# Scaling the recurrent weights of an LSTM by row and block instead of by one power of two for the whole matrix

### Which function is being tuned?

```python
xW = einsum('ntd,dg->ntg', x, Wx) + b
def step(carry, xw_t):
    prev_h, prev_c = carry
    a = xw_t + prev_h @ Wh
    i, f, o = (sigmoid(a[:, n*256:(n+1)*256]) for n in range(3))
    g = tanh(a[:, 768:])
    next_c = f * prev_c + i * g
    next_h = o * tanh(next_c)
    return (next_h, next_c), next_h
_, hs = scan(step, (h0, zeros), swapaxes(xW, 0, 1))
return x + swapaxes(hs, 0, 1)
```

### Which lines change?

Each partition, and on it each of the two blocks of 128 rows of Wh, gets a power of two of its own, from the maximum of that row alone. wh_hi and wh_lo are divided by it and h is multiplied by it, so that the product has the fixed scale 2^22 and the scale of the injected projection is a constant. The two small matmuls that carried the maximum over the partitions and the steps that followed move to the general path, which scales Wh again. Block 0 is scaled as soon as its own two pieces are reduced; step 1 waits for the parts of wh_hi one by one. ScalarE takes over one cast of x, VectorE does its two subtractions for x_lo ahead of its second cast of Wx, TensorE's warm-up has 3 matmuls instead of 20 and the bridge ahead of step 1 has 12 instead of 3 and 8; the first products are ordered by block. On GpSimd the cast of x comes after the splitting of h0. The renewal of h_hat is two ScalarE instructions instead of one.

```diff
-WARM_UP = 20
-BRIDGE = (3, 8)
+WARM_UP = 3
+BRIDGE = (3, 12)
 TOP_BANK = 1
 
 H_SCALE = 2.0 ** 14
 W_TOP = 2.0 ** 14
 W_LEAST = 2.0 ** -20
+W_LIMIT = 255.0
+H_BASE = 2.0 ** 8
+ROW_SCALE = W_TOP * H_BASE
 EXPONENT = 0x7F800000
 TOLERANCE = 2.0 ** -19
-DELTA_LIMIT = 2.0 ** -10 * H_SCALE
+DELTA_LIMIT = 2.0 ** -12 * H_BASE
...
-W_PIECES = 2 * BLOCKS
-CUT_BY_DVE = 2
...
-FIRST_PRODUCTS = [(0, tile) for tile in range(5)] + [(1, 0), (1, 1), (1, 2), (0, 5), (1, 3), (0, 6), (1, 4), (0, 7), (1, 5), (1, 6), (1, 7)]
+FIRST_PRODUCTS = [(k, tile) for k in range(BLOCKS) for tile in range(REGIONS)]
...
             for k in range(BLOCKS):
                 rest_wx(k)
+            pool.wait_ge(s_small, 16)
+            for k in range(BLOCKS):
+                part = slice(k * ROWS, (k + 1) * ROWS)
+                pool.wait_ge(s_scale[k], 3)
+                nc.gpsimd.tensor_scalar(h0_scaled[:, part], h0_sb[:, part], w_unscale[:, k:k + 1], None, ALU.mult).then_inc(s_h0, 1)
+            pool.wait_ge(s_h0, 2)
+            nc.gpsimd.tensor_copy(h0_parts[:, 0], h0_scaled[:, :]).then_inc(s_h0, 1)
+            pool.wait_ge(s_h0, 3)
+            nc.gpsimd.tensor_tensor(h0_rest[:, :], h0_scaled[:, :], h0_parts[:, 0], ALU.subtract).then_inc(s_h0, 1)
+            pool.wait_ge(s_h0, 4)
+            nc.gpsimd.tensor_copy(h0_parts[:, 1], h0_rest[:, :]).then_inc(s_h0, 1)
+            pool.wait_ge(s_h0, 5)
+            nc.gpsimd.tensor_tensor(h0_parts[:, 2], h0_rest[:, :], h0_parts[:, 1], ALU.subtract).then_inc(s_h0, 1)
             pool.wait_ge(s_x[0], 16)
             nc.gpsimd.tensor_copy(x_hi[:, 1, places(0)], x_sb[:, places(0), 1]).then_inc(s_xhi[0][1], 1)
...
-            pool.wait_ge(s_small, 16)
-            pool.wait_ge(s_scale, 5)
-            nc.gpsimd.tensor_scalar(h0_scaled[:, :], h0_sb[:, :], w_unscale[:, 0:1], None, ALU.mult).then_inc(s_h0, 1)
...
                     act.wait_ge(s_h[m], s.h_count)
-                nc.scalar.activation(h_hat[:, s.place, :, ROWS:ROWS + COLS], h_f32[s.sweep % 2][:, s.place], ACT.Copy,
-                                     scale=H_SCALE).then_inc(s_hat, 1)
-
-            def run(steps):
+                    nc.scalar.activation(own(h_hat[:, s.place], m), h_f32[s.sweep % 2][:, s.place, m], ACT.Copy,
+                                         scale=h_scale[:, m:m + 1]).then_inc(s_hat, 1)
...
-                        nc.scalar.activation(eye_scaled[:, :], eye_sb[:, :], ACT.Copy, scale=full_scale[:, 0:1]).then_inc(s_eye, 1)
+                        nc.scalar.activation(eye_scaled[:, :], eye_sb[:, :], ACT.Copy, scale=ROW_SCALE).then_inc(s_eye, 1)
...
             act.wait_ge(s_x[1], 16)
-            nc.scalar.activation(x_hi[:, 1, places(1)], x_sb[:, places(1), 1], ACT.Copy).then_inc(s_xhi[1][1], 1)
+            for k in range(BLOCKS):
+                nc.scalar.activation(x_hi[:, k, places(1)], x_sb[:, places(1), k], ACT.Copy).then_inc(s_xhi[1][k], 1)
...
-            act.wait_ge(s_scale, 3)
-            nc.scalar.activation(wh_hi[:, 1, CUT_BY_DVE:], wh_raw[:, 1, CUT_BY_DVE:], ACT.Copy, scale=w_scale[:, 0:1]).then_inc(s_whi["act"], 1)
-            act.wait_ge(s_scale, 6)
-            act.reg_load(unscale, un_scale[0:1, 0:1].bitcast(I32))
-
-            run(MAIN[1:])
+            act.wait_ge(s_scale[1], 2)
+            nc.scalar.activation(wh_hi[:, 1, gate_blocks(0)], wh_raw[:, 1, gate_blocks(0)], ACT.Copy, scale=w_scale[:, 1:2]).then_inc(s_whi["act"], 1)
+            run(MAIN[1:], 1.0 / ROW_SCALE)
...
                 for s in steps:
                     t = s.t
                     pe.wait_ge(s_hi[0], t)
+                    if t == 1:
+                        pe.wait_ge(s_whi["dve"], 1)
                     recur(s, IFG0, 0)
                     pe.wait_ge(s_hi[1], t)
+                    if t == 1:
+                        pe.wait_ge(s_whi["act"], 1)
                     recur(s, IFG0, 1).then_inc(s_ifg[0], 1)
                     recur(s, IFG1, 0)
+                    if t == 1:
+                        pe.wait_ge(s_whi["dve"], BLOCKS)
                     recur(s, IFG1, 1).then_inc(s_ifg[1], 1)
...
-            coarse_copied(pe, (0, TOP_BANK), WHOLE)
-            keep_warm(BRIDGE[0])
-            pe.wait_ge(s_eye_in, 16)
-            pe.wait_ge(s_wmax, W_PIECES + 3)
-            nc.tensor.matmul(psum[0:1, TOP_BANK, 0:P], top_half(row_pow2)[:, 0:1], top_half(eye_sb)[:, 0:P], start=True, stop=True,
-                             skip_group_check=True).then_inc(s_row, 1)
-            pe.wait_ge(s_row_max, 1)
-            nc.tensor.matmul(psum[:, TOP_BANK, P:P + 1], ones[0:1, 0:P], top_half(top_pow2)[:, 0:1], start=True, stop=True,
-                             skip_group_check=True).then_inc(s_all_max, 1)
+            coarse_copied(pe, (0,), WHOLE)
             keep_warm(BRIDGE[1])
             pe.wait_ge(s_eye_coarse, 1)
             inject(MAIN[1])
             pe.wait_ge(s_zero, 5)
-            pe.wait_ge(s_whi["dve"], BLOCKS)
-            pe.wait_ge(s_whi["act"], 1)
             run(MAIN[1:])
...
-                nc.vector.scalar_tensor_tensor(own(h_hat[:, s.place], m), sig_o[:, m], H_SCALE, tanh_c[:, m],
+                if s.t == 0:
+                    dve.wait_ge(s_scale[m], 1)
+                nc.vector.scalar_tensor_tensor(own(h_hat[:, s.place], m), sig_o[:, m], h_scale[:, m:m + 1], tanh_c[:, m],
...
-            dve.wait_ge(s_x[1], 16)
-            nc.vector.tensor_copy(x_hi[:, 0, places(1)], x_sb[:, places(1), 0]).then_inc(s_xhi[1][0], 1)
+            rest_x(1, 0)
+            rest_x(1, 1)
             dve.wait_ge(s_wx[1], 16)
             nc.vector.tensor_copy(wx_hi[:, 1, gate_blocks(0)], wx_raw[:, 1, gate_blocks(0)]).then_inc(s_wxhi["dve"], 1)
+            dve.wait_ge(s_eye_in, 16)
+            nc.vector.tensor_scalar(eye_coarse[:, :], eye_sb[:, :], ROW_SCALE, None, ALU.mult).then_inc(s_eye_coarse, 1)
 
             def largest(k, part):
 
                 dve.wait_ge(s_wh[k][part], 16)
-                at = 2 * k + part
-                nc.vector.tensor_reduce(w_max_of[:, at:at + 1], wh_raw[:, k, gate_blocks(part)].rearrange("p r n -> p (r n)"),
-                                        AX_X, ALU.max, apply_absolute_value=True).then_inc(s_wmax, 1)
+                nc.vector.tensor_reduce(w_max_of[:, k, part:part + 1], wh_raw[:, k, gate_blocks(part)].rearrange("p r n -> p (r n)"),
+                                        AX_X, ALU.max, apply_absolute_value=True).then_inc(s_wmax[k], 1)
+            def powers(k):
+                one = slice(k, k + 1)
+                dve.wait_ge(s_floor, 1)
+                dve.wait_ge(s_wmax[k], W_PIECES)
+                nc.vector.tensor_reduce(w_max[:, one], w_max_of[:, k], AX_X, ALU.max).then_inc(s_wmax[k], 1)
+                dve.wait_ge(s_wmax[k], W_PIECES + 1)
+                nc.vector.tensor_scalar(row_pow2[:, one].bitcast(I32), w_max[:, one].bitcast(I32), EXPONENT, None,
+                                        ALU.bitwise_and).then_inc(s_pow2[k], 1)
+                dve.wait_ge(s_pow2[k], 1)
+                nc.vector.reciprocal(row_inv[:, one], row_pow2[:, one]).then_inc(s_pow2[k], 1)
+                nc.vector.tensor_scalar(h_scale[:, one], row_pow2[:, one], H_BASE, None, ALU.mult).then_inc(s_scale[k], 1)
+                dve.wait_ge(s_pow2[k], 2)
+                nc.vector.tensor_scalar(w_scale[:, one], row_inv[:, one], W_TOP, None, ALU.mult).then_inc(s_scale[k], 1)
+            def unscale(k):
+                nc.vector.tensor_scalar(w_unscale[:, k:k + 1], row_pow2[:, k:k + 1], 1.0 / W_TOP, None, ALU.mult).then_inc(s_scale[k], 1)
+            def scale_wh(k, regions):
+                dve.wait_ge(s_scale[k], 2)
+                nc.vector.tensor_scalar(wh_hi[:, k, regions], wh_raw[:, k, regions], w_scale[:, k:k + 1], None,
+                                        ALU.mult).then_inc(s_whi["dve"], 1)
 
             def first_c(m):
 
@@ -890,42 +955,25 @@
                 dve.wait_ge(s_tanh_g[m], 1)
                 nc.vector.tensor_tensor(own(c, m), sig_if[:, m, 0], tanh_g[:, m], ALU.mult).then_inc(s_c[m], 1)
 
-            rest_x(1, 0)
-            rest_x(1, 1)
             largest(0, 0)
             largest(0, 1)
-            largest(1, 0)
+            powers(0)
+            unscale(0)
+            scale_wh(0, slice(0, REGIONS))
             dve.wait_ge(s_zero, 5)
             first_c(0)
-            largest(1, 1)
-            dve.wait_ge(s_wmax, W_PIECES + 1)
-            nc.vector.tensor_reduce(w_max[:, :], w_max_of[:, :], AX_X, ALU.max).then_inc(s_wmax, 1)
-            dve.wait_ge(s_wmax, W_PIECES + 2)
-            nc.vector.tensor_scalar(row_pow2[:, :].bitcast(I32), w_max[:, :].bitcast(I32), EXPONENT, None,
-                                    ALU.bitwise_and).then_inc(s_wmax, 1)
+            largest(1, 0)
             first_c(1)
-            dve.wait_ge(s_row, 1)
-            nc.vector.tensor_reduce(top_pow2[:, :], psum[0:1, TOP_BANK, 0:P], AX_X, ALU.max).then_inc(s_row_max, 1)
             dve.wait_ge(s_bias, 16)
             copy_coarse(3, FEW)
```

(111 more changed lines are left out.)

### Where does the old version spend its time?

How to read it: one execution, slowest core, us unless ns; L and a number is a source line. 1 busy time by engine, 2 the same in 40 slices (tenths; PEclk the granted TensorE clock), 3 DMA queues, 4 the chain that set the end, 5 groups by cost and what they waited for, 6 DMA issues and landing times.

```text
span 156.6 us, 6281 instructions; the slowest of 8 cores (153.9 to 156.6 us)
## 1 busy us (share of the span) xinstructions
PE 144.8 (92%) x2454; PEld 121.5 (78%) x2454; DVE 110.8 (71%) x563; ACT 91.1 (58%) x434; POOL 16.9 (11%) x33
## 2 busy tenths in 40 slices
PE   6269978989999999999999999999999999999992
PEld 2025634657878777789899999999999999999981
DVE  1139678999899887775876676576667767776686
ACT  3020768777877867765746555565565554554542
POOL 6056150000000000000000000000012122121120
PEclk9969999999999999999999999999999999999998
DMA  3899300000000000000000000000000102002010
GB/s 65 158 271 205 141 0 6 2 0 4 0 4 2 0 4 0 4 2 4 0 6 4 0 4 4 0 4 8 0 4 4 57 0 72 6 0 73 4 67 19
DMA packets 2340, 4.74 MB, mean 30 GB/s; under 512 B 512, under 2 KB 896, under 8 KB 2304
## 3 DMA queue, kind: packets, MB, share of 16 engines
q1 hardware_dynamic: 2304, 4.27, 10.4%
HBM read 3.22 MB, written 1.05 MB: 27 GB/s over the span
## 4 chain that ended last, share of the span: by engine, by line
PE 84%; DVE 8%; issue 5%; ACT 2%; DVEq 0%
PE psum L615 38%; PE psum L603 20%; PE psum L534 18%; PE psum L527 7%; DVE xw_coarse L732 2%; PE psum L558 1%; DVE prod L813 1%; DVE prod L808 1%; ACT sig_if L463 1%; ACT tanh_c L472 1%; DVE x_lo L737 1%; DVE c L818 1%; DVE h_hat L767 1%; DVE ones L725 0%; PE psum L708 0%
## 5 line engine op out<-in xcount | busy, mean ns | idle before, releaser
L615 PE MATMUL psum<-h_hat,wh_hi 128*128 128x64 f16 x848 | 53.7, 193 | 1.0 <-DVE h_hat L767 1.0
L463 ACT ACTIVATE sig_if<-psum 128x128 f32<-128x128 f32 x106 | 29.8, 281 | 32.1 <-PE psum L615 31.9
L615 PEld LDWEIGHTS psum<-h_hat,wh_hi 128*128 128x128 f16 x848 | 38.9, 97 | 2.3 <-DVE h_hat L767 1.8
L615 PE MATMUL psum<-h_hat,wh_lo 128*128 128x64 f16 x544 | 40.1, 192 | 0.0
L808 DVE TENSOR_TENSOR prod<-sig_if,c 128x64 f32<-128x64 f32 x104 | 23.2, 223 | 22.7 <-ACT sig_if L463 22.7
L603 PE MATMUL psum<-xw_hi,eye_scaled 128*128 128x192 f32 (+1 forms) x102 | 32.9, 324 | 0.7 <-ACT tanh_g L465 0.7
L472 ACT ACTIVATE tanh_c<-c 128x64 f32<-128x64 f32 x104 | 20.9, 248 | 16.4 <-DVE c L818 16.4
L615 PEld LDWEIGHTS psum<-h_hat,wh_lo 128*128 128x128 f16 x544 | 29.3, 97 | 0.0
L603 PE MATMUL psum<-xw_lo,eye_scaled 128*128 128x192 f32 (+1 forms) x102 | 27.8, 273 | 0.0
L465 ACT ACTIVATE tanh_g<-psum 128x64 f32<-128x64 f32 x106 | 24.4, 230 | 0.0
L813 DVE TENSOR_TENSOR prod<-sig_if,tanh_g 128x64 f32<-128x64 f32 x106 | 23.1, 218 | 0.0
(11 more groups left out here) (84 smaller groups left out, 169.2 us busy)
## 6 DMA issues: line engine op xcount, KB each, us to landing
wx_raw<-Wx SPq DMA_DIRECT2D x2, 512.0 KB, 8.0
x_sb<-x SPq DMA_DIRECT2D x2, 512.0 KB, 8.8
wh_raw<-Wh SPq DMA_DIRECT2D x4, 256.0 KB, 8.9
y<-y_sb SPq DMA_DIRECT2D x3, 256.0 KB, 2.7
y<-y_sb SPq DMA_DIRECT2D x1, 192.0 KB, 2.2
eye_sb<-eye SPq DMA_DIRECT2D x1, 64.0 KB, 7.2
y<-y_sb SPq DMA_DIRECT2D x1, 64.0 KB, 2.2
bias_sb<-bias SPq DMA_DIRECT2D x1, 4.0 KB, 8.1
```

What stands on the lines that cost most here:

```text
L463: nc.scalar.activation(sig_if[:, m].rearrange("p f c -> p (f c)"), gate_psum(s, m)[:, 0:2 * COLS], ACT.Sigmoid, scale=unscale).then_inc(s_ ...
L615: done = nc.tensor.matmul(gate_psum(s, bank)[:, at * COLS:(at + 1) * COLS], weights[:, k, r], state[:, k, first:first + COLS], start=False ...
```

### How long did it take before?

| | us |
|---|---|
| median of 3 runs | 159.45 (158.39 to 159.67) |
| the profiled execution's own time | 158.38 |
| its span, slowest core (core 4) | 156.6 |
| spans of the 8 cores | 153.9 to 156.6 |
| TensorE busy (matmuls) | 144.8 (92%) |
| VectorE busy | 110.8 (71%) |
| ScalarE busy | 91.1 (58%) |
| GpSimd busy | 16.9 (11%) |

### What was expected?

Ahead of step 1 the landing of Wh and then VectorE's unbroken work, not TensorE, were taken as the limit. First gates about 1.0 us earlier, less 0.1 us for GpSimd's cast, gave 158.5 us, range 157.5 to 159.5.

### Did it help?

Slower: a run takes 2.5% more time than it did.

| | before | after |
|---|---|---|
| median of 4 runs, us | 159.12 (158.39 to 159.67) | 163.20 (162.79 to 169.16) |
| ratio to the kernel before | 1 | 1.0252, 95% interval 1.0196 to 1.0307 |
| profiled execution, its own time, us | 158.38 | 162.81 |
| span of the slowest core, us | 156.6 (core 4) | 161.0 (core 5) |

The change made the kernel 2.5% slower; the prediction was 158.5 us. (Every ratio here leaves out executions like the highest one, 169.16 us, in which two cores of one die ran at a granted clock of 0.81; the medians and ranges count them.)

What follows compares the result with a forecast made beforehand.

Steps and rivals of the forecast that it cites:

- The stretch ahead of step 1: Ahead of step 1: VectorE's links after Wh lands end with block 1's products near 22.05 us, first gates about 1.0 us earlier.
- The last reduction and powers of block 1: VectorE ahead of step 1: expected after the coarse copies at 19.9 us, done by 21.2 us.
- busy without a break: VectorE ahead of step 1: expected to work continuously from the landing of Wh at 15.11 us.
- After step 1 the recurrence is the same chain as before, so what is saved ahead of it should stay saved: Steps after step 1: chain unchanged, so the gain of about 1.0 us ahead of it is kept.
- I give back 0.1 us: Step 1: GpSimd's cast of x now falls there and may slow VectorE, costing 0.1 us.
- The later sweeps gain only short ScalarE instructions off the path: Later sweeps: the only addition is short ScalarE instructions off the path, with no time added.
- The way to the other side: Around step 1: TensorE idles, half clock costs about 1.5 us; with slower h_hat 160.5 us; chance of over 1% slower 0.09.
- The scale operands: VectorE's h_hat: per-partition scales slow each a little more, counted with the clock loss towards 160.5 us.
- The chance given to slower, 0.09: Whole kernel: slower by over 1% at 0.09, against 0.65 within 1% and 0.26 faster by over 1%.
- the 1.0 us that was to be gained: Ahead of step 1: first gates come about 1.0 us earlier than before.

### Why was the prediction wrong?

The kernel got 2.5% slower because the change gave the VectorE instruction that ends every step an operand with one value per partition. That scalar_tensor_tensor multiplies by the scale and writes h_hat or delta, 128x64. With a constant it takes 218 to 225 ns, with the per-partition operand 278 to 284. There are two of them per step, one behind the other, between tanh_c and the next matmuls, in each of 53 steps. Put into the kernel before, with nothing else changed, this operand alone took the time from 159.2 to 164.25 us (ratio 1.0288). Taken out of the changed kernel alone, it brought 163.2 us back to 159.59 (1.0032).

Point by point:

- **The stretch ahead of step 1** was forecast link by link: products of block 1 at 22.05 us, about 1.0 us gained. They started at 21.91, and on the slowest core step 1's sig_o moved from 23.90 to 22.74 us. The mechanism was right and the links came out nearly as forecast; that the end agrees within 0.14 us is in part luck. The last reduction and powers of block 1 got 1.3 us where their own terms (0.64 and 0.75) make 1.4 and 1.5 was measured. VectorE wasn't busy without a break either: it waited 0.48 us for the second piece of Wh, until 15.62, but had reduced the first before. The gain is real, with a reserve on its size: how early a core comes to step 1 depends also on when Wh lands there, and that differs between cores and executions. Over the eight cores step 1 came at 22.9 us on average before the change and at 21.1 after it. In later executions of kernels with the new order the slowest core had step 1 anywhere from 22.80 to 24.10 us, and with the old order once at 25.02.
- **"After step 1 the recurrence is the same chain as before, so what is saved ahead of it should stay saved"** is the step that failed. The chain has the same instructions, but two of them got a new kind of operand. A delta step rose from 2.41 to 2.53 us, and steps 1 to 53 from 128.95 to 134.11 us on a core at full clock. Of these 5.2 us the operand alone makes 4.7 (133.65 us in the old kernel with it).
- **"I give back 0.1 us"** for GpSimd's cast of x, which now falls into step 1, named the right collision. With the per-partition operand in place steps 1 to 5 took 9.81 us in the changed kernel and 9.72 in the old one with the operand, 0.1 more; with the constant back in place the cast's new position cost 0.4 us there (9.73 us, and 9.30 with the cast back in its old place).
- **"The later sweeps gain only short ScalarE instructions off the path"** was right about ScalarE and wrong by "only". The 40 renewals of 332 ns instead of 20 of 293 cost nothing: with one instruction again, steps 19 to 36 took 45.08 us, exactly as with two. But 66 instructions of VectorE for delta and 40 for h_hat had been lengthened too.
- **The way to the other side** named both things that happened, and weighed them wrongly. The clock fell on the slowest core (0.55 at 22 to 24 us), as forecast, but cost 0.4 us where 1.5 was reckoned (in two other profiled executions one core did lose 1.3 to 1.4 us so). The scale operands, put beside it as a little more for h_hat, 0.5 us by the sum, were the main cause at 4.7, and delta wasn't counted. The chance given to slower, 0.09, was too small for a cost that comes back with every step and had not been priced.
- **TensorE's 92% busy** is no sign that VectorE is off the path. Before the change the windows give TensorE 50.00 of the 50.00 us between 100 and 150 us, and yet 0.12 us more on VectorE made each of these steps 0.12 us longer. The wait of sig_if for TensorE's products of delta, 0.89 us and then 1.00, is the sign that these products end the step, and they start only when delta is written.

A price could have been had from the trace of the kernel before. Its groups have the same kind of instruction at other lengths, with a constant and with a per-partition scale:

```profile
L935 DVE SCALAR_TENSOR_TENSOR agrees<-c,c_met 128x128 bf16<-128x128 f32 x1 | 0.3, 291 | 0.1
L746 DVE SCALAR_TENSOR_TENSOR wh_lo<-wh_raw,w_scale,wh_hi 128x256 f16<-128x256 f32 x8 | 3.8, 478 | 0.0
```

With a constant it took 218 ns for 64 columns and 291 for 128 (the comparisons at the end, which write bfloat16; two of the four took 282 to 283). That is 1.0 to 1.14 ns per column, and an estimate of 410 to 437 ns for 256. With w_scale per partition the making of wh_lo took 478 ns for 256 columns, 41 to 68 more. Even 40 ns, times two, times 53, are 4 us by this estimate, four times the gain that was being summed. Measured were 60 ns, which would make 6.4 us if every step were lengthened by both; 4.7 were added, since from step 15 to step 24 the time didn't change and before that only a part of it showed.

ScalarE shows such a price as well: its scaling of eye, 128x128, took 388 ns with a per-partition scale and 297 with the constant that the change gave it. The Trainium skill, in ScalarE: Activation LUTs, section What ACT_TABLE_LOAD costs, says that each per-partition pointer operand adds about 93 ns to an ACTIVATE; the trace's 91 agrees.

Of the 1.0 us that was to be gained, nothing was left even with the constant back in place. By the timelines three losses eat it. GpSimd's cast of x held up a VectorE sum by the 0.4 us named above; that the kernel's time falls when the cast is moved back isn't shown (ratio 1.0010 after 1.0032, each known to about 0.004). On cores whose clock fell, steps 1 to 5 took 0.3 to 0.7 us more than on the others. And the last step took 2.81 us in the two kernels with the constant instead of 2.46, which is no cost of the operand, since the old kernel with the operand has 2.59; the changed kernel has both, 2.93. There VectorE sits idle for 0.46 us ahead of a reduction of delta in the step before; what it waits for stays open, and no run was made for it:

```profile
147.35 0.72 DVE L801 TENSOR_REDUCE delta_max<-delta 128x1 f32<-128x544 f16 x1 [0.46 <-DVE delta L793]
```

A fourth loss, ahead of step 1, was in no sum. The change makes eye_coarse, a VectorE instruction of 128x128, ahead of the reductions of Wh. On five of eight cores it took 0.21 to 0.23 us. On the other three GpSimd had begun its subtraction for wx_lo before it, and it took 1.42 to 2.45 us. Core 7, with the other of the two latest step 1 (22.75 us), is one of them:

```profile
12.67 2.38 POOL L413 TENSOR_TENSOR wx_lo<-wx_raw,wx_hi 128x1024 fp32r<-128x1024 f32 x1 [2.42 <-DVE wx_hi L917]
13.71 1.42 DVE L919 TENSOR_SCALAR eye_coarse<-eye_sb 128x128 bf16<-128x128 f32 x1 [1.11 <-DMA eye_sb<-eye]
15.05 1.26 DVE L924 TENSOR_REDUCE w_max_of<-wh_raw 128x1 f32<-128x512 f32 x2
```

The reductions follow without a wait for Wh, so up to 1.2 us of the gain may lie here on such a core; no run has eye_coarse in another place.

### What carries over to other kernels?

A change that turns a constant into a per-partition value changes the price of every instruction that reads it. Before summing what is saved once, ahead of a loop, list the instructions inside the loop whose operands the diff touches, price them from rows that have both kinds, and multiply by the steps. That product is an upper estimate, since a step that something else ends doesn't grow: here 60 ns, two per step, over 53 steps make 6.4 us, of which 4.7 appeared, and they outweighed the 1.2 us saved ahead by four to one. In a recurrence, judge what is on the path by the chain from one step to the next, not by which engine is busy all the time.

### What did the runs show of the hardware that was not expected?

- A scalar_tensor_tensor of VectorE at 128x64, float32 to float16, takes 59 to 60 ns longer with a per-partition scalar from memory than with a constant, in both kernels; in the old one the value was the same in both forms. VectorE's scaling of eye, 128x128, took 285 ns with a per-partition scale before the change and 0.21 to 0.23 us with a constant after it, where nothing held it up.
- GpSimd feels it too. Its additions of h and x, 128x128, which run beside the pair of delta instructions, took 454 ns before the change and 560 after; 560 (median) in the old kernel with the operand, 453 in the new one with the constant. The group before the change:

```profile
L384 POOL TENSOR_TENSOR y_sb<-h_f,x_sb 128x128 f32<-128x128 f32 x16 | 7.3, 454 | 121.9 <-DVE h_f L762 121.9
```

and the same group after it, 106 ns longer each:

```profile
L396 POOL TENSOR_TENSOR y_sb<-h_f,x_sb 128x128 f32<-128x128 f32 x16 | 9.0, 560 | 123.8 <-DVE h_f L780 123.8
```

- A 0.61 us cast on GpSimd makes a 0.35 us pair of VectorE sums, whose two inputs both lie in SBUF, take 0.77. The Trainium skill, GPSIMD Engine Reference, section 1, Specifications, says that GpSimd shares its SBUF interfaces with VectorE and contends with instructions that have two SBUF inputs; the trace agrees, in that the second sum ends only after the cast, at 21.84 us against 21.76.
- This scaling of eye has a single tensor input, and it too waited for GpSimd where GpSimd had begun first. With the constant it took 0.21 to 0.23 us on the five cores where it started before GpSimd's subtraction of 2.4 us, and lasted to the end of that subtraction, within 0.1 us, on the three where it started after (0.12, 0.04 and 1.04 us after).
- Eight more matmuls in the bridge ahead of step 1, 20 instead of 12, didn't keep TensorE's clock: on core 5 it was at 1.00 until 22 us and at 0.71 and 0.72 in the next two windows. TensorE had been busy for 1.21 of the 3 us up to 22. The Trainium skill, TensorE: Matmul & The Clock Gate, section Part 1: The HAM clock gate, says that the array is passed half its clock pulses when it has been idle and all of them when it has been busy; these rows show the fall between the two levels, 2.4 and 1.2 GHz, behind such a stretch.
